# Opening of a fused attention and expert kernel: scales from row bounds, and another order of the first tiles

### What does this kernel compute?

```python
x = x + attn(layernorm(x))        # x is 4 x 1024 x 256, float32
x = x + ffn(layernorm(x))

def attn(x):                      # H = 16, Q_LORA 192, KV_LORA 64, NOPE 64, ROPE 64, V 128
    q = ((x @ Wqa) @ Wqb)         # per head: q_nope, q_pe
    c_kv, k_pe = split(x @ Wkva)
    q_pe, k_pe = rope(q_pe), rope(k_pe)
    k_nope, v = split(c_kv @ Wkvb)
    probs = softmax(causal(concat(q_nope, q_pe) @ concat(k_nope, k_pe).T * 128 ** -0.5))
    return (probs @ v) @ Wo

def ffn(x):                       # 16 experts, top 2 by softmax, and a shared expert
    y = sum over the top 2 of prob * (silu(x @ Wg) * (x @ Wu)) @ Wd
    return y + (silu(x @ Sg) * (x @ Su)) @ Sd
```

### What was edited?

The scale of a folded query block comes no longer from the block's largest magnitude. For each row of the inner dimension the largest magnitude of `Wqa` times that of the other factor is taken, and one product with ones sums it over the rows. That bound is there before the blocks are. Blocks are split straight from PSUM (no float32 copy). The rotary blocks have a scale of their own (`A_PE`) and go first; the latent blocks follow. The three first norms share one run of the inverse root and write to three buffers. The order of the ten first projections is changed, and the queries of tiles 0 and 1 are turned in halves of eight heads. Folding of the output weights, all magnitudes but the first ones and the reduce across partitions on GpSimd move into section 0. The filler products go from 15, 10 and 14 to 9, 0 and 4.

```diff
+OPENING = [("lat", 0), ("pe0", 0), ("pe1", 0), ("lat", 1), ("pe0", 1), ("pe1", 1), ("q0", 0), ("q0", 1), ("q1", 0), ("q1", 1)]
...
-            load(r_nopeT[0:NOPE], wqb_nopeT[0:NOPE], s.w_k)
-            load(r_wkT, wkT, s.w_k)
-            load(r_wqaT[:, 0, :], wqaT[0:P, :], s.w_a)
...
+            load(r_wqaT[:, 0, :], wqaT[0:P, :], s.w_a0)
+            load(r_pe[:, 0, :], wqb_peT[0:P, :], s.w_a0)
+            load(r_nopeT[0:NOPE], wqb_nopeT[0:NOPE], s.w_k)
+            load(r_wkT, wkT, s.w_k)
...
+            def turn_half_queries(n, g):
+                sp.wait_ge(s.rope_done, n + 1)
+                sp.wait_ge(*released(f"q{g}", n))
+                done = q_in[n] if g else half_in[n]
+                sp.dma_start_transpose(qT[:, n].rearrange("p s n -> p (s n)")[:, g * HALF:(g + 1) * HALF].rearrange("p (k n) -> p k n", n=P),
+                                       early_flat[n][:, g * HALF:(g + 1) * HALF]).then_inc(done, 16)
...
             for n in range(2):
                 turn_keys(n)
-                turn_queries(n)
+                for g in range(2):
+                    turn_half_queries(n, g)
             turn_first_keys(0)
...
+        def first_norms(eng):
+            eng.wait_ge(s.stats, 3)
+            inverse_roots(eng, Steps(eng, s.ln_s, LN_STEPS, lambda per, k: k), 0, 3)
+            eng.sem_inc(s.ln_s, 2 * LN_STEPS)
+            for k in range(3):
+                hi, lo = first_xs[k][:, 0:D], first_xs[k][:, D:2 * D]
+                if k > 0:
+                    eng.wait_ge(s.ln1_done, 2 * k)
+                eng.tensor_scalar(xn[:, :], first_x[k], ln_mv[:, k, 0:1], ln_w[:, 1, k:k + 1], ALU.subtract, ALU.mult).then_inc(xn_s[0], 1)
...
+            pe_.wait_ge(s.w_a0, 16 * 2)
+            for n in range(4):
+                fold_queries(n, 0)
+            pe_.wait_ge(s.w_a1, 16 * 2)
+            for n in range(4):
+                fold_queries(n, 1).then_inc(s.wq_made, 1)
+                if n == 1:
+                    pe_.wait_ge(s.rows_ready, 1)
+                    row_sum(f_ps[:, 0:1], 8)
+                    row_sum(f_ps[:, 0:1], 9)
+                    mm(f_ps[:, 1:2], ones32, row_kv[:, :], True, True).then_inc(s.row_sums, 1)
...
+            pe_.wait_ge(s.lo_made, 1)
+            latent(0)
+            pe_.wait_ge(s.lo_made, 3)
+            project(0, "pe0", H * NOPE, 512)
+            pe_.wait_ge(s.lo_made, 5)
+            project(0, "pe1", H * NOPE + 512, 512)
+            pe_.wait_ge(s.rows_ready, 2)
+            row_sum(s_ps[:, 3, 0:1], 8)
+            row_sum(s_ps[:, 3, 0:1], 9).then_inc(s.row_sums, 1)
+            latent(1)
+            project(1, "pe0", H * NOPE, 512)
+            project(1, "pe1", H * NOPE + 512, 512)
+            fold_block(4)
+            fold_block(5)
+            fold_block(6)
+            pe_.wait_ge(s.lo_made, 7)
+            project(0, "q0", 0, 512)
+            fold_block(7)
+            project(1, "q0", 0, 512)
+            pe_.wait_ge(s.lo_made, FIRST)
+            project(0, "q1", 512, 512)
+            project(1, "q1", 512, 512)
             pe_.wait_ge(s.c_ready, 1)
-            fold_out(0, 1)
-            pe_.wait_ge(s.amax_ready, 1)
-            pe_.transpose(f_ps[0:2, 0:P], amax[:, 0:2], id32[:, :]).then_inc(s.amax_turned, 1)
...
-            busy_id(s_ps[:, 1, :], 10)
...
-            fold_out(1, H // 4)
-            busy_id(s_ps[:, 3, :], 14)
-            first_scores(0)
+            busy_id(s_ps[:, 3, :], 4)
+            for u in range(2):
+                for h in range(2):
+                    scores(0, u, h)
...
+            def row_bounds():
+                for k, (rows, done) in enumerate(((P, s.w_a0), (QLB, s.w_a1))):
+                    dve.wait_ge(done, 16 * 2)
+                    largest(row_a[0:rows, k:k + 1], r_wqaT[0:rows, k, :])
+                    last = largest(row_b[0:rows, k:k + 1], r_pe[0:rows, k, :])
+                link(last)
+                first_means()
+                dve.wait_ge(s.w_kv, 16)
+                largest(row_kv[:, :], r_kv.rearrange("p k n -> p (k n)"))
+                link(dve.tensor_tensor(row_ab, row_a, row_b, ALU.mult))
+                dve.sem_inc(s.rows_ready, 1)
...
-            means(0, -1)
+            row_bounds()
+            first_scales()
             constants()
-            first_weights()
+            query_bounds()
             latent_lo(0)
             latent_copy(0)
-            query_lo(0, 0)
-            query_lo(0, 1)
-            rope_sum(0)
+            query_scales()
             latent_lo(1)
             latent_copy(1)
+            means(3, -1)
+            rope_sum(0)
+            lo_parts(5, 6)
             rope_lo(0)
-            rope_sum(1)
+            lo_parts(6, 8)
+            rope_product(1)
+            query_lo(0, 0)
+            rope_turned(1)
+            lo_parts(8, 9)
+            rope_lo(1)
+            query_lo(0, 1)
             query_lo(1, 0)
             query_lo(1, 1)
...
-            rope_lo(1)
-            out_magnitudes()
             maxima(0, 0)
             maxima(0, 1)
-            means(3, -1)
-            other_scales()
...
+                    if (t, k) == (0, 0):
+                        other_magnitudes()
+                    if (t, k) == (0, 1):
+                        out_magnitudes()
...
-            for t in range(NT):
+            section(0)
+            other_scales()
+            for t in range(1, NT):
                 section(t)
...
-            norm(pool, 0, -1)
-            norm(pool, 1, -1)
-            norm(pool, 2, -1)
+            first_norms(pool)
...
                 if has(n):
                     rope(n)
+                if t == 0:
+                    pool.wait_ge(s.amax_ready, 1)
+                    pool.partition_all_reduce(amax_all[:, A_O:A_R + 1], amax[:, A_O:A_R + 1], P,
+                                              bass.bass_isa.ReduceOp.max).then_inc(s.amax_reduced, 1)
```

More of the change, by code:

```diff
@@ L46 @@
 WMAX = 64.0
+WBOUND = 2.0 ** 14
 HSCALE = 2.0 ** -15
@@ L113, in due @@
     return (k, sub) == (None, None) if not has(t) else places_in(t)[name] == (k, sub)
+OPENING = [("lat", 0), ("pe0", 0), ("pe1", 0), ("lat", 1), ("pe0", 1), ("pe1", 1), ("q0", 0), ("q0", 1), ("q1", 0), ("q1", 1)]
+OPENING_HI = [("lat", 0), ("lat", 1), ("q0", 0), ("q1", 0), ("q0", 1), ("q1", 1)]
 def side_jobs():
-    order = []
-    for t in range(-2, NT + 2):
+    order = list(OPENING)
+    for t in range(NT + 2):
         jobs = [(name, tile) for name, tile in (("lat", t + 2), ("pe0", t + 2), ("pe1", t + 2), ("q0", t + 2), ("q1", t + 2),
@@ L192, in build @@
         wd_sb = sb("wd_sb", [P, 2, E, 2, D], F16)
[L193 to L196, removed]
+        amax = sb("amax", [P, 9], F32)
+        amax_all = sb("amax_all", [P, 9], F32)
+        winv = sb("winv", [P, 9], F32)
+        wamp = sb("wamp", [P, 9], F32)
         fac = sb("fac", [P, 10], F32)
[L198 to L203, removed]
+        f_att, f_root, f_qr, f_k, f_out, f_sgh, f_sd, f_guh, f_ed, f_qn = (fac[:, k:k + 1] for k in range(10))
+        row_kv = sb("row_kv", [P, 1], F32)
+        row_q = sb("row_q", [P, 10], F32)
+        row_a, row_b, row_n, row_ab = row_q[:, 0:2], row_q[:, 2:4], row_q[:, 4:8].rearrange("p (k h) -> p k h", k=2), row_q[:, 8:10]
         amax_e = sb("amax_e", [P, 40], F32)
@@ L279, in build @@
         q_in = [sem(f"queries_in{k}") for k in range(2)]
+        half_in = [sem(f"half_queries_in{k}") for k in range(2)]
+        first_xT_in = [sem(f"first_xT_in{k}") for k in range(3)]
         x1_in = [sem(f"x1_in{k}") for k in range(2)]
@@ L308, in build @@
         r_wr, at = cut(gb, at, KD, E)
-        r_wq = work[:, 0:KD * (NQ + 2 * C)].rearrange("p (k n) -> p k n", k=KD)
         QLB = QL - P
-        WQ_ORDER = (2, 3, 0, 1)
+        BLOCKS = [(c, m) for c in (2, 3, 0, 1) for m in range(KD)]
         SPLITS = [
-            (r_wq[:, :, NQ:], wq[:, 0, :, NQ:], wq[:, 1, :, NQ:], P, A_KV),
-            *((r_wq[:, :, a:a + 512], wq[:, 0, :, a:a + 512], wq[:, 1, :, a:a + 512], P, A_Q)
-              for a in (H * NOPE, H * NOPE + 512, 0, 512)),
+            (r_kv, wq[:, 0, :, NQ:], wq[:, 1, :, NQ:], P, A_KV),
+            *((s_ps[:, n % 4, :], wq[:, 0, m, c * 512:(c + 1) * 512], wq[:, 1, m, c * 512:(c + 1) * 512], P, A_PE if c > 1 else A_Q)
+              for n, (c, m) in enumerate(BLOCKS)),
             *((r_out[:, a:a + 4], wout[:, 0, a:a + 4], wout[:, 1, a:a + 4], P, A_O) for a in (0, 4)),
@@ L655, in half_tiles, with inverse_roots @@
             return [(g, j) for g, j0, j1 in halves(i)[h] for j in range(j0, j1)]
+        qT_flat = [qT[:, k, :, :].rearrange("p a n -> p (a n)") for k in range(2)]
         def s_off(i, g):
             return g * (P if i == 0 else 2 * P if i == 1 else 512)
[L660 to L666, removed]
+        def inverse_roots(eng, st_, k0, k1):
+            var, y, u = (ln_w[:, a, k0:k1] for a in range(3))
             st_.do(eng.tensor_scalar(var, ln_mv[:, k0:k1, 1], EPS, None, ALU.add))
@@ L684, in norm @@
             if has(n):
-                if n > 0:
```

(126 more changed lines are left out.)

210 lines of the change are left out of this document (111 added, 99 removed).

### Where does the old version spend its time?

The page is one execution under the profiler, slowest core; times in us unless marked ns, Lnnn a source line. Parts: engine busy times, 40 slices in busy tenths (PEclk is TensorE's granted clock), DMA queues, the critical chain, the costliest instruction groups (busy, mean ns, idle before and its releaser), DMA issues.

```text
span 1596.2 us, 44798 instructions
## 1 busy us (share of the span) xinstructions
PE 1471.8 (92%) x16430; PEld 1086.7 (68%) x16431; DVE 1223.2 (77%) x2657; ACT 1006.1 (63%) x2344; POOL 992.3 (62%) x1596
## 2 busy tenths in 40 slices
PE   8869999999899999998899999988999999889990
PEld 3546777777667777776677777766777776667870
DVE  4777788788778888887677778887777888666666
ACT  3456666666566667666566676666667666557770
POOL 4457856443587754576877797668877664264450
PEclk9989999999999999999999999999999999999995
DMA  6358832133345223314534333146442311347518
GB/s 194 71 132 173 144 76 48 40 65 61 84 78 106 59 49 63 69 33 86 97 71 76 71 66 60 23 73 121 76 73 59 65 30 33 96 128 249 159 51 318
DMA packets 331027, 144.66 MB, mean 91 GB/s; under 512 B 278498, under 2 KB 321541, under 8 KB 330824
## 3 DMA queue, kind: packets, MB, share of 16 engines
q1 hardware_dynamic: 305744, 105.67, 33.0%
q10 hardware_dynamic: 18168, 19.41, 4.1%
q0 software_dynamic: 6912, 16.83, 3.3%
HBM read 47.04 MB, written 29.53 MB: 48 GB/s over the span
## 4 chain that ended last, share of the span: by engine, by line
PE 70%; DVE 9%; DMA 6%; ACT 5%; issue 3%; SPq 3%; POOL 1%; ACTq 0%; POOLq 0%; DVEq 0%
PE of_ps L704 28%; PE s_ps L704 25%; PE t_ps L878 14%; DMA qT<-work 3%; DVE pT L1686 2%; SPq L482 1%; ACT work L1074 1%; ACT probs L1204 1%; PE of_ps L986 1%; DVE smax L1659 1%; DVE weights L1896 1%; ACT pT L1071 1%; PE t_ps L972 1%; SPq L495 1%; DVE work L1493 1%
## 5 line engine op out<-in xcount | busy, mean ns | idle before, releaser
L1686 DVE TENSOR_TENSOR pT<-t_ps,pT 128x512 f16<-128x512 f32 (+3 forms) x688 | 410.2, 597 | 136.8 <-ACT pT L1071 134.0
L1071 ACT CAST pT<-t_ps 128x512 f16<-128x512 f32 (+3 forms) x688 | 355.6, 517 | 231.6 <-PE t_ps L878 230.9
L704 PE MATMUL s_ps<-kT,qT 128*128 128x512 f16 (+3 forms) x2112 | 473.5, 336 | 4.2 <-DMA qT<-work 3.1
L878 PE MATMUL t_ps<-id,probs 128*128 128x128 f32 x2304 | 379.5, 280 | 17.9 <-DVE pT L1686 8.4
L878 PEld LDWEIGHTS t_ps<-id,probs 128*128 128x128 f32 x2304 | 257.4, 141 | 100.7 <-issue 46.2
L704 PEld LDWEIGHTS of_ps<-ckv,pT 128*128 128x128 f16 x6912 | 241.7, 98 | 41.2 <-DVE o_sb L1522 9.5
L704 PE MATMUL of_ps<-ckv,pT 128*128 128x64 f16 x6912 | 258.5, 193 | 7.1 <-DVE o_sb L1522 6.5
L704 PEld LDWEIGHTS s_ps<-kT,qT 128*128 128x128 f16 x2112 | 203.0, 98 | 73.2 <-DMA qT<-work 3.8
L1204 ACT ACTIVATE probs<-s_ps,nmax 128x640 f32<-128x640 f32 (+3 forms) x256 | 245.9, 961 | 0.0
L704 PE MATMUL of_ps<-weights,xT 128*128 128x512 f16 (+1 forms) x936 | 197.4, 347 | 21.2 <-DVE work L1493 9.1
L1641 DVE TENSOR_REDUCE nmax<-s_ps 128x1 f32<-128x640 f32 (+3 forms) x200 | 192.2, 961 | 19.4 <-PE s_ps L704 19.2
(11 more groups left out here) (237 smaller groups left out, 2377.6 us busy)
## 6 DMA issues: line engine op xcount, KB each, us to landing
wgu_sb<-wgu ACTq DMA_DIRECT2D x8, 704.0 KB, 4.7
work<-lists SPq DMA_DIRECT2D x40, 128.5 KB, 2.4
qT<-lists SPq DMA_DIRECT2D x40, 128.5 KB, 2.3
x_sb<-x SPq DMA_DIRECT2D x32, 128.0 KB, 2.5
x<-x SPq DMA_DIRECT2D x32, 128.0 KB, 2.6
dense<-den SPq DMA_DIRECT2D x32, 128.0 KB, 2.4
weights<-dense ACTq DMA_DIRECT2D x1, 4096.0 KB
qT<-y_exp SPq DMA_DIRECT2D x16, 256.0 KB, 6.7
```

What stands on the lines that cost most here:

```text
L704: return pe_.matmul(o, a, b, start=start, stop=stop)
L878: last = pe_.transpose(t_ps[:, h, c * P:(c + 1) * P], probs[:, u % 2, g * L + j * P:g * L + (j + 1) * P], id32[:, :])
L1071: return act.copy(o, i)
L1686: dve.tensor_tensor(pT[:, u % 2, 1, h, 0:w], t_ps[:, h, 0:w], pT[:, u % 2, 0, h, 0:w], ALU.subtract).then_inc(s.lo_p, 1)
```

### What were the times without the change?

| | |
|---|---|
| median of 3 runs | 1596.87 us (1593.77 to 1598.42) |
| profiled execution, its own time | 1598.72 us |
| span of the profiled execution | 1596.2 us |
| mean granted TensorE clock | 0.98 |
| busy: TensorE, VectorE, ScalarE, GpSimd | 92%, 77%, 63%, 62% |

### Faster or slower?

The kernel needs nearly the same time, 0.33% more.

The changed kernel took 1601.22 us (median of 32 runs, 1595.73 to 1606.09) beside 1596.57 us for the kernel before (median of 32 runs on the same chips). The ratio is 1.0033, 95% interval [1.0022, 1.0043]: slower by 0.33%, some 5 us, where 6 us less was forecast, and outside the stated range. Two of the 32 runs of the kernel before were slow ones, over 1.5% above its fastest, and the ratio leaves them out. The two profiled executions alone don't show it: 1598.29 us after, 1598.72 before, the first 2.9 us under its median and the second 2.2 us over its own. Single profiled executions differ by some us, and what a change is worth is taken from the ratios.

A forecast was written before the change was run, and what follows sets the result against it. The prediction took the opening's chain (fold, maxima, scale, split, project, rotate, turn) as the bound before section 1, with TensorE 92% busy behind it. Sum: 12 - 6 = 6 us less, 1590.5 us, range 1584 to 1597.

The forecast's parts named there:

- The first step that failed: Before section 1: VectorE waits for the cross-partition reduce, with only 3 to 4 us of other work over its 5.7.
- The second step that failed: In section 0: 3.8 us of output folding on TensorE, three or four copies on ScalarE; gaps absorb some.
- Take-back: In section 0: the work moved there takes 6 us back from the opening's gain, after gaps absorb some.
- The third step that failed: Opening: latent product near 20.5 us, key turn near 34, last half turn 51.5; tile 1's scores about 12 us earlier.
- a gain or loss of the opening stays to the end: Behind section 1: TensorE is 92% busy there, so what the opening saves should stay saved.
- The way to the other side: VectorE with magnitudes and reduce holds section 1 back over 12 us, TensorE at lower clock: 1600 us; chance of slower 0.06.

### Why the forecast of 6 us less turned into 5 us more

**The main cause of the measured outcome** is the work that the change moved into section 0: folding the output weights, all magnitudes but the first, and the reduce across partitions on GpSimd. With all of it ahead of section 0 again, and everything else of the change kept, the kernel took 0.9934 of the kernel before instead of 1.0033, 15.8 us less. So the rest of the change is a gain of some 10 us and the place of the late work a loss of some 16 us, where the forecast took back 6. Not all of either is spent in its own stretch: the kernel with the late work ahead led by only 0.9 us at the first turned output and by 9.1 at the 9th, and in between its granted clock was 1.00 from 100 us on, where the kernel before had 0.83, 0.73 and 0.93 in three stretches of 10 us and the changed kernel 0.83, 0.83, 0.76 and 0.89 in four. Section 0, from its first turn of probabilities (the products with which TensorE transposes them) to that of section 1, took 20.6 us before, 34.5 us with the change, and 21.8 us with the late work ahead.

**What of the late work costs.** With the reduce replaced by a plain copy, and nothing else changed, the time fell by 6.1 us (1.0033 to 0.9995). With the folds alone moved ahead it fell by 7.2 us by the times, and by some 5 us by the first output turn of the trace, once the 2.6 us by which that profiled run's weights were late are taken off. The rest, some 2.5 us by the times and 5 by the trace, falls to magnitudes and scales on VectorE; that share is the difference, it takes the parts to add up, and it wasn't run alone.

**The first step that failed: who pays for the reduce.** The prediction had VectorE wait for the result, 5.7 us less the 3 to 4 us of other work that VectorE had over it, so some 2 us. VectorE didn't wait at all: the reduce was issued at 90.67 us and its result used at 91.90. The engine that makes the reduce paid: GpSimd began its next operation at 98.08, 6.98 us after the end of the reduce's row, and that operation is the lo part of tile 0's output, for which the output turn waited, then ScalarE (7.98 us) and TensorE (3.20 us). In the kernel before the same pause was there to be read behind the reduce issued at 61.26, 1.6 us longer than GpSimd's input needed:

```profile
68.68 0.25 POOL L667 TENSOR_SCALAR ln_w<-ln_mv 128x1 f32<-128x1 f32 x1 [7.04 <-issue]
```

The 5.7 us between issue (61.26) and use (66.96) there was VectorE's own: it waited 1.82 us for TensorE's scores and then had other work, so the 5.7 us wasn't the length of the reduce. The Trainium skill, GPSIMD Engine Reference, section Instruction dispatch, says that the first call to freshly loaded code on GpSimd pays about 6 us with no instruction of its own in the profile. The pauses here (6.98 us, and 7.67 us with the folds ahead) are near that size, somewhat longer, and as invisible; the trace doesn't show what the engine does in them. They aren't a cost of the first reduce alone: the second one, in section 13, has 6.81 us behind it in the changed kernel and 7.09 in the kernel before.

**The second step that failed: what the folds cost in a section.** The prediction took 3.8 us of folding for work that idle time would partly absorb, with nothing for waits. In section 0 the products take 5.2 us and the folds share one PSUM bank (the buffer that TensorE writes to), so TensorE and ScalarE take turns with it: TensorE waits 0.82 and 2.48 us for ScalarE's copies, which stand behind exponentials in ScalarE's order, and the next probabilities are turned only behind them. Before, the folds had two banks and stood where TensorE waited for the turned queries.

**Take-back, as a sum.** It was forecast as 6 us. In the trace it is 14.0 us on TensorE, from the first turn of section 0 (6.5 us ahead) to that of section 1 (7.5 us behind), and 18.8 us up to the first turned output (12.3 us behind). By the times, with the late work put ahead again, it is 15.8 us.

**The third step that failed: what the opening gains.** The forecast had about 12 us at the scores of tile 1, with the first latent product near 20.5 us, the first key turn near 34 and the last half turn's end at 51.5. Measured: 29.10, 44.02 and 61.07, where the whole turns ended at 65.25 before, so a gain of 4 us there. The chain was the right one. The scales, forecast near 13 us, were ready at 15.3, and three terms were missing:

- the clock. TensorE waits 2.14 us for the row bounds at 11.1 us, the granted clock falls within that wait, and TensorE runs at 0.50 until 33 us, so that the head products take 10.8 us, where the kernel before did them in 6.3 at 1.00;
- ScalarE's queue. One issue among its loads held ScalarE for 9.41 us; its first split came at 20.04, though the scales were there at 15.3;
- the DMA engines. They are over 90% busy for most of 27 us with 7.84 MB. That was so before too (7.75 MB, to 26 us), when nothing waited behind it. The turns of the three norms, the first put in at 19.23 (forecast: near 19.5), took 3.3 to 7.3 us to land. The Trainium skill, DMA: Bandwidth & Descriptors, section Issuing engines are not separate DMA queues, says that transfers issued from several engines run on the same 16 DMA engines. The trace agrees: turns on the SP queue landed in 5.2 us (median) beside ScalarE's loads and in 2.4 without them.

With late work ahead, ten filler products in the wait, and the six loads behind the rotary copies the latent product comes at 22.15, the key turn at 36.73 and the last half turn's end at 54.55, some 2 to 3 us behind the forecast, and the kernel took 1576.87 us, 0.9910 [0.9875, 0.9944]. The clock by itself was worth little: with it held and the loads still at the start TensorE waited 4.76 us for the turned norm, and the time fell by 2 us, within the intervals.

**What held.** That a gain or loss of the opening stays to the end. With late work ahead, the fillers gave 3.1 us at the first turned output and 2.9 at the last, and the later loads another 6.5 and 5.2. The same holds for section 0: 5.4 us less lag at the first turned output without the reduce was 6.3 us less at the last.

**The way to the other side** that the prediction named, VectorE holding section 1 back at the lower clock and 1600 us, was near in time (1601.22) and half right in kind: section 0 did take more than 12 us (14.0), VectorE's magnitudes and scales do stand in TensorE's 5.55 us wait ahead of section 1, and the clock does fall to 0.50 in that wait. But VectorE didn't wait for the reduce, and GpSimd's pause and the folds were the larger parts by the times. It was given a chance of 0.06.

### What carries over to other kernels?

Work moved out of an opening is free only where its own engine has a gap in the new place: ask what the engine that does it is needed for next, not only who uses the result. A distance between issue and use in a trace is an upper bound that the user may set; what a GpSimd reduce takes of its engine is read from the start of that engine's next operation, if its input was ready. And when a chain is shortened, list what ran beside it unseen (loads on the same DMA engines, an engine's own queue, the clock's fillers), since that sets the new end.

### What did the runs show of the hardware that had not been expected?

- Behind a reduce across partitions GpSimd started nothing for 6.98 us, while the result was in use 1.23 us after the start of its row. All 15 reduces of the eight traces have such a gap, from 6.80 to 7.97 us (the longest with another wait in it), the second one of a kernel like the first. With a plain copy in the same place the next operation started 0.14 us after the copy's start.
- Full occupation of TensorE didn't bring the clock back. From 14 to 33 us it was busy all the time at 0.50, up to 29.1 us with float32 products (four of 512 columns over 64 rows, then the head products of 128 columns); at 33 us, within float16 products of 512 columns, it went to 1.00. The same head products ran at 1.00 throughout where TensorE had waited 0 and 0.17 us ahead of them. With the fillers alone they were entered at 1.00, and at 18.2 us the clock fell to 0.50 with TensorE busy since 15.25, behind a wait of 1.21 us. So the clock can also fall some time behind a wait, in the midst of work.
- The issue of one load (704 KB) on ScalarE's queue, right behind one of 2048 KB, lasted 9.41 us (10.03 to 12.33 in five other kernels), against some 0.5 us for most others. Issued at 28.70, in the kernel with the loads later, it lasted 0.85 us.
